# Two linear-attention layers on one core: the greatest k turned on VectorE, k'v with one column group per head or pair of quadrants, a compact build of the attention matrix

**Trace summary.** How to read it: one execution, slowest core, us unless ns; L and a number is a source line. 1 busy time by engine, 2 the same in 40 slices (tenths; PEclk the granted TensorE clock), 3 DMA queues, 4 the chain that set the end, 5 groups by cost and what they waited for, 6 DMA issues and landing times.

```text
span 974.6 us, 14227 instructions
## 1 busy us (share of the span) xinstructions
PE 949.1 (97%) x5082; PEld 794.9 (82%) x5082; DVE 589.8 (61%) x1215; ACT 402.8 (41%) x611; POOL 278.8 (29%) x308
## 2 busy tenths in 40 slices
PE   4999999999999999999999999999999999999987
PEld 3778888888888888887888888888888888888875
DVE  5666746656565565755777665565755656565563
ACT  5335344442533534344363544425344433533522
POOL 2022423304242131423124333042422304242230
PEclk9999999999999999999999999999999999999999
DMA  7543030120303003031440301203030120302002
GB/s 230 214 153 130 1 130 0 43 86 0 129 0 117 12 5 124 0 130 60 176 175 1 141 1 47 83 0 129 0 129 0 43 86 0 129 0 114 16 1 87
DMA packets 19610, 71.22 MB, mean 73 GB/s; under 512 B 3392, under 2 KB 3448, under 8 KB 13440
## 3 DMA queue, kind: packets, MB, share of 16 engines
q1 hardware_dynamic: 19584, 70.88, 19.1%
HBM read 54.10 MB, written 16.78 MB: 73 GB/s over the span
## 4 chain that ended last, share of the span: by engine, by line
PE 95%; DVE 3%; issue 1%; ACT 0%; POOL 0%; POOLq 0%; SPq 0%; DVEq 0%; ACTq 0%
PE psum_w L368 54%; PE psum_k L368 18%; PE psum_k L553 5%; PE psum_k L591 5%; PE psum_t L581 3%; PE psum_t L431 3%; PE psum_t L418 3%; PE psum_t L526 1%; PE psum_t L395 1%; DVE y L896 0%; DVE x_in L658 0%; DVE y L766 0%; PE psum_k L563 0%; PE psum_t L531 0%; PE psum_t L404 0%
## 5 line engine op out<-in xcount | busy, mean ns | idle before, releaser
L1042 POOL TENSOR_TENSOR xT_low<-xT,xT_high 128x512 fp32r<-128x512 f32 x60 | 77.3, 1288 | 236.1 <-ACT xT_high L948 234.7
L971 ACT ACTIVATE gate<-psum_t,film_shift,film_scale 128x512 f32<-128x512 f32 x64 | 49.7, 777 | 143.2 <-PE psum_t L431 113.2
L1034 POOL TENSOR_SCALAR x_var<-x_moments 128x4 f32<-128x4 f32 x16 | 3.7, 229 | 367.7 <-DVE x_moments L652 359.8
L368 PE MATMUL psum_k<-w_high_k,xT_high 128*128 128x512 f32 x256 | 105.0, 410 | 0.5 <-DVE y L896 0.5
L368 PE MATMUL psum_w<-w_high_v,xT_high 128*128 128x512 f32 x256 | 103.7, 405 | 0.1
L368 PE MATMUL psum_w<-w_high_q,xT_high 128*128 128x512 f32 x256 | 101.5, 396 | 0.0
L368 PE MATMUL psum_w<-w_high_v,xT_low 128*128 128x512 f32 x256 | 101.1, 395 | 0.0
L368 PE MATMUL psum_k<-w_high_k,xT_low 128*128 128x512 f32 x256 | 101.1, 395 | 0.0
L368 PE MATMUL psum_w<-w_low_q,xT_high 128*128 128x512 f32 x256 | 101.0, 395 | 0.0
L368 PE MATMUL psum_w<-w_high_q,xT_low 128*128 128x512 f32 x256 | 101.0, 395 | 0.0
L368 PE MATMUL psum_w<-w_low_v,xT_high 128*128 128x512 f32 x256 | 100.9, 394 | 0.0
(11 more groups left out here) (126 smaller groups left out, 1924.3 us busy)
## 6 DMA issues: line engine op xcount, KB each, us to landing
x_in<-x_between_layers SPq DMA_DIRECT2D x9, 1024.0 KB, 4.8
x_res<-in_x SPq DMA_DIRECT2D x8, 1024.0 KB, 6.8
x_between_layers<-x_res SPq DMA_DIRECT2D x8, 1024.0 KB, 3.9
x_in<-in_x SPq DMA_DIRECT2D x7, 1024.0 KB, 4.8
x_res<-x_between_layers SPq DMA_DIRECT2D x7, 1024.0 KB, 6.8
out_x<-x_res SPq DMA_DIRECT2D x7, 1024.0 KB, 3.9
raw_weights<-in_L_cond_film_emb_W SPq DMA_DIRECT2D x4, 1024.0 KB, 6.2
raw_weights<-in_L_cond_W_emb SPq DMA_DIRECT2D x4, 1024.0 KB, 5.1
```

Of the source, the lines that this page charges most:

```text
L368: mm = pe.matmul(bank, lhs[:, c, rows_of_tile], rhs[w][:, c, :], start=(c == 0 and n == 0), stop=(c == CHUNKS - 1 and n == 2))
L971: act.activation(gate[:, c % 2, :], psum_t[:, c % 2, :, :].rearrange("p t s -> p (t s)"), ACT.Silu, scale=film_scale[:, cond, c:c + 1].rea ...
L1042: pool.tensor_tensor(xT_low[:, c, :], xT[:, c % 2, :], xT_high[:, c, :], ALU.subtract)\
```

**Timings so far.**

| what | value |
|---|---|
| time, median of 3 runs | 976.93 us (976.09 to 977.97) |
| the profiled execution: time, span | 976.61 us, 974.6 us |
| VectorE busy | 589.8 us (61%) |
| ScalarE busy | 402.8 us (41%) |
| GpSimd busy | 278.8 us (29%) |
| granted TensorE clock, mean | 0.996 of full speed |

**Reference program.**

```python
xn = layernorm(x) * scale + bias
q, k, v = xn @ Wq + bq, xn @ Wk + bk, xn @ Wv + bv
k = where(mask, -inf, k); v = where(mask, 0, v)     # layer 1: k + (1 - mask) * -1e6
q = softmax(q, over the features of a head)
k = softmax(k, over the positions)
attn = einsum('bhse,bhsd->bhed', k, v)              # k'v
y = einsum('bhtd,bhed->bhte', q, attn)              # layer 1: 'bnhd,bhdl->bnhl', attn not turned
h = layernorm(y) * (1 + film_scale) + film_shift    # from silu(cond) @ film_emb_W
x = x + silu(h) @ W_out + b_out
```

**Patch.**

- The greatest k is turned by VectorE in blocks of 32 x 32 (`dve.transpose`), reduced over the free axis, combined over the four groups of 32 partitions with shifted copies, and turned back as rows from a broadcast operand. The transposes of k_max and the matmul that spreads the shift leave TensorE, and so does a copy on ScalarE. The bias of k comes by DMA in a layout made for this.
- k'v is one matmul per head, chunk and tile, with 32 (layer 0) or 64 (layer 1) columns of k_exp, which write to their own partitions of the output, and with the 32 or 64 columns of the head's v and the two mask columns. The products between heads are no longer computed. The output fills one bank of PSUM.
- The attention matrix is built from that compact form: times of whole rows of 4 x 32 or 4 x 64 columns, then a copy into the blocks of att; in layer 0 the turn is done by VectorE's transpose.
- The sizes and order of the buffers differ, so that operands start at multiples of 64 bytes.

```diff
-VCOLS = P + 2
+SUMS = 2
+VCOLS = HEADS[0] * (DIM // HEADS[0] + SUMS)
 BCOLS = P + 4
+QUAD = 32
+BLOCKS = DIM // QUAD
...
         raw = sb("raw_weights", [P, 2 * CHUNKS, DIM])
         bias_q = sb("bias_q", [P, DIM])
-        bias_v = sb("bias_v", [P, CHUNKS, P])
+        bias_v = sb("bias_v", [P, CHUNKS * P // 2])
         bias_o = sb("bias_o", [P, DIM])
         param_in = sb("param_in", [PARAMS, LAYERS, P])
         params = sb("params", [P, LAYERS, PARAMS])
         ident = sb("ident", [P, P])
-        ones = sb("ones", [P, P], F32R)
-        head_blocks = [sb(f"head_blocks_{n}", [P, P]) for n in range(LAYERS)]
         minus_half = sb("minus_half", [P, TILES])
...
+        group_sum = sb("group_sum", [P, BATCHES])
         xT = sb("xT", [P, 2, SEQ])
         xT_high = sb("xT_high", [P, CHUNKS, SEQ], F32R)
         xT_low = sb("xT_low", [P, CHUNKS, SEQ], F32R)
         k_max = sb("k_max", [P, DIM])
-        k_top = sb("k_top", [P, 3, CHUNKS])
-        k_shift = sb("k_shift", [P, CHUNKS, P], F32R)
+        k_turned = sb("k_turned", [P, BLOCKS, QUAD])
+        k_top = sb("k_top", [P, 6, BLOCKS])
+        bias_k = sb("bias_k", [P, LAYERS, BLOCKS])
         k_shift_rows = sb("k_shift_rows", [P, DIM])
         k_exp = sb("k_exp", [P, TILES, DIM])
-        v = sb("v", [P, TILES, CHUNKS, VCOLS])
+        v = sb("v", [P, TILES, VCOLS])
         q = sb("q", [P, TILES, DIM])
         q_max = sb("q_max", [P, TILES, HEADS[0]])
         qT = sb("qT", [P, TILES, CHUNKS, P])
         att_sums = sb("att_sums", [P, CHUNKS, 2])
-        att_scale = sb("att_scale", [P, 2, CHUNKS])
+        att_scale = sb("att_scale", [P, CHUNKS])
...
-        att_psum = quads[:, 0:CHUNKS, :]
-        att_turned_psum = psum_k[:, 0, :].rearrange("p (g n) -> p g n", n=P)
+
+        def head_view(tile, layer, extra=0):
+
+            n = DIM // HEADS[layer] + extra
+            return tile[:, 0:CHUNKS * n].rearrange("p (g n) -> p g n", n=n)
+
+        def v_of(layer):
+            n = DIM // HEADS[layer] + SUMS
+            return v[:, :, 0:HEADS[layer] * n].rearrange("p t (h n) -> p t h n", n=n)
+
+        def att_psum_of(layer):
+            return head_view(psum_k[:, 0, :], layer, SUMS)
...
+            def load_bias_v(layer):
+                width = DIM // HEADS[layer]
+                row = key(layer, BIAS_NAMES[layer][V]).rearrange("(g a n) -> a g n", g=CHUNKS, n=width)
+                for a_head in range(P // width):
+                    sp.dma_start(head_view(bias_v, layer)[a_head * width:(a_head + 1) * width, :, :],
+                                 row[a_head].partition_broadcast(width)).then_inc(bias_v_loaded, 16)
...
+            for layer in range(LAYERS):
+                for quad in range(P // QUAD):
+                    sp.dma_start(bias_k[quad * QUAD:(quad + 1) * QUAD, layer, :],
+                                 key(layer, BIAS_NAMES[layer][K]))\
+                      .then_inc(bias_k_loaded, 16)
...
-                pe.wait_ge(k_max_done, TILES * (i + 1))
-
-                if with_output:
-                    pe.wait_ge(gate_ready, CHUNKS * (i - 1) + 3)
-                else:
-                    pe.wait_ge(xT_ready, CHUNKS * i + 3)
-                for c in range(CHUNKS):
-                    mm = pe.transpose(psum_t[:, 0, c, :], k_max[:, c * P:(c + 1) * P], ident[:, :])
-                mm.then_inc(k_max_turned, 1)
                 v_projection(2)
-
-                pe.wait_ge(k_shift_ready, i + 1)
-                pe.matmul(psum_t[:, 0, :, :].rearrange("p c n -> p (c n)"), ones[:, :],
-                          k_shift[:, :, :].rearrange("p c n -> p (c n)"), start=True, stop=True)\
-                  .then_inc(k_shift_spread, 1)
                 v_projection(3)
...
                 pe.wait_ge(v_masks_ready, 2 * (i + 1))
                 for g in range(CHUNKS):
                     for t in range(TILES):
-                        mm = pe.matmul(att_psum[:, g, 0:VCOLS], k_exp[:, t, g * P:(g + 1) * P], v[:, t, g, :],
-                                       start=(t == 0), stop=(t == TILES - 1))
+
+                        for h in range(P // width):
+                            of_head, at = slice(h * width, (h + 1) * width), g * P + h * width
+                            mm = pe.matmul(att_psum_of(layer)[of_head, g, :], k_exp[:, t, at:at + width],
+                                           v_of(layer)[:, t, g * (P // width) + h, :],
+                                           start=(t == 0), stop=(t == TILES - 1))
                 mm.then_inc(att_done, 1)
...
-                def turn_att():
-
-                    pe.wait_ge(att_built, i + 1)
-                    for g in range(CHUNKS):
-                        mm = pe.transpose(att_turned_psum[:, g, :], att_of[layer][:, g, 0:P], ident[:, :])
-                    mm.then_inc(att_turned, 1)
...
                     turn_film(layer_film)
-                if layer == 0:
-                    turn_att()
                 turn_q(0)
...
+            def turn_k_max(i):
+
+
+                dve.wait_ge(k_max_done, TILES * (i + 1))
+                dve.transpose(k_turned[:, :, :].rearrange("p b r -> p (b r)"), k_max[:, :]).then_inc(k_max_turned, 1)
+
+            def k_shift_of(i, layer):
+
+                of_quad, other_half, of_half, other_quad, of_all, shift = (k_top[:, n, :] for n in range(6))
+                steps = K_TOP_STEPS * i
+                half = P // 2
+                dve.wait_ge(k_max_turned, i + 1)
+                dve.tensor_reduce(of_quad, k_turned[:, :, :], AX_X, ALU.max).then_inc(k_top_step, 1)
+                dve.wait_ge(k_top_step, steps + 1)
+                dve.tensor_copy(other_half[0:half, :], of_quad[half:P, :]).then_inc(k_top_step, 1)
+                dve.tensor_copy(other_half[half:P, :], of_quad[0:half, :]).then_inc(k_top_step, 1)
+                dve.wait_ge(k_top_step, steps + 3)
+                dve.tensor_tensor(of_half, of_quad, other_half, ALU.max).then_inc(k_top_step, 1)
+                dve.wait_ge(k_top_step, steps + 4)
+                for to in range(P // QUAD):
+                    frm = to ^ 1
+                    dve.tensor_copy(other_quad[to * QUAD:(to + 1) * QUAD, :], of_half[frm * QUAD:(frm + 1) * QUAD, :])\
+                       .then_inc(k_top_step, 1)
+                dve.wait_ge(k_top_step, steps + 8)
+                dve.tensor_tensor(of_all, of_half, other_quad, ALU.max).then_inc(k_top_step, 1)
+                dve.wait_ge(k_top_step, steps + 9)
+                if fixed(i, 0):
+                    dve.wait_ge(bias_k_loaded, 16 * LAYERS * (P // QUAD))
+                dve.tensor_tensor(of_all, of_all, bias_k[:, layer, :], ALU.add).then_inc(k_top_step, 1)
+                dve.wait_ge(k_top_step, steps + 10)
+                dve.tensor_tensor(shift, bias_k[:, layer, :], of_all, ALU.subtract).then_inc(k_top_step, 1)
+                dve.wait_ge(k_top_step, steps + 11)
+
+                dve.transpose(k_shift_rows[:, :].rearrange("p (b r) -> p b r", r=QUAD),
+                              shift.unsqueeze(2).to_broadcast([P, BLOCKS, QUAD])).then_inc(k_shift_rows_ready, 1)
...
                 if with_output:
-                    for c in range(CHUNKS):
-                        split_gate(i - 1, c)
+                    split_gate(i - 1, 0)
+                turn_k_max(i)
+                if with_output:
+                    split_gate(i - 1, 1)
+                k_shift_of(i, layer)
+                if with_output:
+                    split_gate(i - 1, 2)
+                    split_gate(i - 1, 3)
                 if fixed(i, 0):
                     greatest_masks(0)
 
-                dve.wait_ge(k_max_turned, i + 1)
-                dve.tensor_reduce(k_top[:, 0, :], psum_t[:, 0, :, :], AX_X, ALU.max).then_inc(k_top_step, 1)
-                dve.wait_ge(k_top_step, 3 * i + 1)
-                bias_k = params[:, layer, BK:BK + CHUNKS]
-                dve.tensor_tensor(k_top[:, 1, :], k_top[:, 0, :], bias_k, ALU.add).then_inc(k_top_step, 1)
-                dve.wait_ge(k_top_step, 3 * i + 2)
-                dve.tensor_tensor(k_top[:, 2, :], bias_k, k_top[:, 1, :], ALU.subtract).then_inc(k_top_step, 1)
-                dve.wait_ge(k_top_step, 3 * i + 3)
-                dve.tensor_tensor(k_shift[:, :, :], ident[:, :].unsqueeze(1).to_broadcast([P, CHUNKS, P]),
-                                  k_top[:, 2, :].unsqueeze(2).to_broadcast([P, CHUNKS, P]), ALU.mult)\
-                   .then_inc(k_shift_ready, 1)
                 dve.wait_ge(k_shift_rows_ready, i + 1)
                 for t in range(TILES):
                     dve.tensor_tensor(k_exp[:, t, :], psum_k[:, t, :], k_shift_rows[:, :], ALU.add)\
                        .then_inc(k_shifted, 1)
                 if fixed(i, layer * BATCHES):
-                    v_bias_blocks(layer)
                     dve.wait_ge(bias_q_loaded, 16 * (layer + 1))
...
                 dve.wait_ge(att_done, i + 1)
-                dve.tensor_copy(att_sums[:, :, :], att_psum[:, :, P:VCOLS]).then_inc(att_step, 1)
```

(121 more changed lines are left out.)

**Estimate beforehand.** TensorE was taken to bound the kernel (949.1 of 974.6 us busy). Savings of 10.4 us (k_max and shift), 3.9 (att transposes) and 29 (k'v) sum to 43 us off 977, so 934 us, range 925 to 948.

**Effect.** Change in run time: -3.8%.

The changed kernel takes 939.5 us, median of 4 runs (938.89 to 939.87), against 976.66 us for the kernel before in the same comparison: ratio 0.962, interval 0.9609 to 0.9632. It is faster by about 37 us; 934 us was forecast.

The account below looks back on a forecast made before the run.

Parts of the forecast that it names:

- the cheap case of k'v: k'v on TensorE: column groups run side by side, taking 1.6 us (layer 0) and 1.9 us (layer 1), from 3.57 us.
- danger case: k'v on TensorE: every short record keeps 0.11 us, so 14 us in layer 0, 7 in layer 1; kernel about 1,070 us.
- a middle iteration: TensorE's chain per iteration: 0.65 us off for k_max, 2.0 (layer 0) or 1.7 (layer 1) for k'v, 0.49 for att.
- VectorE stays ahead of TensorE: VectorE gains two 0.7 us turns and about ten small operations, but loses waits of 27.6 and 35.9 us in sum.
- one reduction for all: Whole kernel: TensorE savings in 16 iterations, eight per layer, come off nearly one for one, 43 us off 977.

**Why the prediction was right, and where its steps missed.**

**The main cause.** The forecast was 934 us, within 925 to 948 us. TensorE bounded the kernel and bounds it still (97% busy in both profiles), so the work taken from it came off the end: 40.3 us less busy time, 37.9 us less span, 976.7 to 939.5 us. The larger part is k'v, the product of exp(k) and v, with each head or pair of heads' worth of columns on its own column group of TensorE. It fell from 3.57 us an iteration to 1.23 us with 16 heads and to 2.02 us with 8 heads. The gain is entirely that matmuls on different column groups run side by side. With the very same matmuls reordered so that 32 records in a row used one column group (a float32 matmul shows as two records), k'v took 3.89 and 3.70 us and the kernel 969.3 us, 29.8 us more; with 8 records in a row, 2.70 and 2.64 us and 953.5 us. In both orders records start about 30 ns apart with 16 heads, and only at a change of column group do three of them start within 10 ns of the one before. The smaller part is the removal of the transposes of k_max and of the spreading matmul: that alone on the old kernel gave 969.0 us against 977.3 us. The rest is the turn of the attention matrix, which left TensorE with 16 heads (0.44 us in the chain of a middle iteration, 8 iterations); it was not run alone.

The Trainium skill, "TensorEngine Tiling (Array Packing)", section "Key Properties", says that different tiles of the array can load weights and multiply in parallel. These runs agree: interleaved order was 3.2 times as fast as one-group order with four groups (3.89 to 1.23 us) and 1.8 times with two (3.70 to 2.02 us). "TensorE: Matmul & The Clock Gate" of the Trainium skill, section "Wait — 56ns, not 53.3ns?", gives a floor of about 25 ns from the start of one matmul to the next. Within one column group nothing here contradicts it (30 ns a record); across four groups the mean distance was 9.6 ns a record, or 19 ns a float32 matmul of two records (1.23 us for 128 records), and the measurement decides.

**Step: the cheap case of k'v.** The prediction scaled a product that already used four column groups and took 1.6 and 1.9 us, allowing for the issue of many records. Measured 1.23 and 2.02 us: the allowance was too large with four groups and slightly too small with two, together 2 us more gain than forecast. Its danger case, every short record at the old 0.11 us, did not come near: the mean was 0.01 us with 16 heads and 0.03 us with 8.

**Step: a middle iteration.** Forecast gain 3.1 us in layer 0 and 2.35 us in layer 1; measured about 3.25 and 2.05 us. For layer 0 the terms are 2.34 us for k'v, 0.67 us for the k_max work and 0.44 us for the turn of the attention matrix (the 0.49 us of the forecast is that of iteration 7 alone), less the 0.15 us named next. For layer 1 the terms are 3.57 - 2.02 = 1.55 us for k'v and 0.67 us for the k_max work (0.44 for four transposes, 0.23 for the matmul), less 0.15 us that appears right behind k'v, where the two output projections went from 5.52 to 5.67 us. That last term was missing from the sum. It also appears with k'v in the two slower orders (5.69 and 5.67 us), so it goes with the narrow matmuls and not with their speed. The old kernel has the like behind the film product, which also uses 32 columns of weights: 5.77 us for 24 matmuls that take 5.58 us elsewhere. The Trainium skill, "TensorEngine Tiling (Array Packing)", "Key Properties", says that changing the tiling mode drains the engine; the 0.15 us fits that, and no run here isolates it.

**Step: VectorE stays ahead of TensorE.** The prediction let VectorE stay ahead because its waits for the turn of k_max and for the spread rows would go. This failed in iteration 0, the largest single miss. That iteration, which also computes the film scale and shift, should have gained about 3 us and became 0.3 us longer. VectorE paces it: normalising the next x, building the attention matrix, and only then copying the film rows that TensorE's next product needs. With k'v shorter TensorE only waited longer (3.3 and 0.9 us, where it was 2.2 and 0), and the product behind the wait (8 matmuls, 16 records) took 3.58 us in place of 1.95 with the granted clock at 0.68 of full speed in that window, part of it at 1.2 GHz, against 1.00 before. The length of the wait does not explain the clock: with the k_max work alone moved to VectorE, TensorE waited 2.15 us there, as in the old kernel, and the product took 3.58 us all the same. What decides how early the clock falls stays open, so 1.6 us of this miss may be bad luck. Copying those rows before the build of the matrix, in iteration 0 alone, made that iteration 4.05 us shorter and the kernel 936.0 us. Iteration 7, the other one with film work, shows a new wait of 0.9 us on the first copy of film rows and gained 2.6 us instead of 3.25; that wait was not tested by itself.

**Step: one reduction for all.** The time of 43 us less was summed over 16 equal iterations. Iteration 0 (3.4 us short), iteration 7 (0.5 us), layer 1 (0.3 us in each of seven) and the last iteration (1.6 us gained, not 2.35) account for most of the difference, partly offset by 0.1 us more in each of six iterations of layer 0. In the last one, 12 matmuls of the output projection took 3.83 us in place of 3.46, in a stretch with a granted clock of 0.64 in place of 0.69. The interval 925 to 948 us held because these are small beside the main terms; that the total came within 6 us owes something to errors of opposite sign.

**What was not in the prediction: the places of the buffers.** The change moves one buffer of 32 bytes so that the operands behind it, the turned activations of all projections among them, again start at multiples of 64 bytes, as they did before. With that buffer put back to its old place the kernel took 947.6 us: the 512-column matmuls came 0.2344 us apart, not 0.2324 us, over some 3,000 of them. This gives no gain over the kernel before, but without it 8 of the 37 us would have been lost.

**What to carry to other kernels.**

Narrow matmuls on separate column groups pay by overlap only: let consecutive matmuls alternate between groups, since the same matmuls in runs of 32 on one group were no faster than whole-width ones. When the bounding engine gets shorter, look at each special iteration for the wait that will now end last; a copy for which the bounding engine already waits goes ahead of work that it needs later, and a wait of TensorE can cost clock as well: 1.6 us on the product behind it here, though after two waits of the same length one kernel paid it and another did not. When buffer sizes change, check where the large operands land: 32 bytes were worth 8 us here.

**What the runs showed of the hardware that was not expected.**

- With the turned activations and the buffers behind them starting at odd multiples of 32 bytes rather than multiples of 64, float32r matmuls of 512 columns were 0.8% slower (0.2344 against 0.2324 us apart). Within multiples of 64 the distance also differed: the output projection ran at 2.76 us for 12 in the old kernel and 2.79 us with only the greatest k changed. The cause was not found.
- Overlap comes at each change of column group and nowhere else in the two orders with long runs on a group: three records start less than 10 ns after the one before, 45 for 15 changes and 9 for 3 with 34 columns, 21 for 7 and 3 for 1 with 66 columns; the others start about 30 and 58 ns apart. A guess of two records at each change had given 3.4 and 3.3 us for runs of 32, where 3.89 and 3.70 us were measured.
- The weights seem able to set the pace: the film turn's records, with 8 moving columns but 128 columns of weights, took 1.68 us for 16 in iteration 7, 0.105 us each, while records with 34 moving columns and 32 columns of weights on one group took 0.030 us. No run changed the weights alone.
